# One program block for attention, experts and mixing, with fixed buffer homes and work of the next stage placed in the tail of the one ahead

## The edit

All stages share one program block, one set of PSUM banks and one pool of semaphores, which are no longer given back between stages. The buffers of the later stages have fixed homes: `bands`, `left` and `right` lie where `project` had `xn`, `t2` and its swapped and raw weight tiles, and hold the split queries, keys and values, then the split expert weights, then the split attention rows. Waits on single semaphores stand where the barriers stood. The loads and splits of the first key head run beside the shared expert. The scores that open the attention come right behind the shared expert on TensorE. The first expert's tokens are transposed 8 units before the attention ends, and the first two experts' gate and up weights are split on GpSimd in that tail. The first two row tiles of the mixing are split beside the last expert. Mixing uses four PSUM banks in place of two, and VectorE prepares tile t + 2 ahead of mixing tile t. In `project`, the shared rows are stored from ScalarE's queue, the wait for the bias parts comes behind the first products, and the six routing weights are computed ahead of the wait for the positions.

The lines @@ name the engine's program that the lines under them belong to.

```diff
-def project(nc, ins, d, keep):
+def project(nc, ins, d, keep, block):
...
+        p_t, p_p, p_v = (keep["psum"][:, a:b, :] for a, b in ((0, 2), (2, 6), (6, 8)))
-        block = ctx.enter_context(nc.Block())
...
@@ @block.sync
-            for t in range(NT):
-                sp.wait_ge(down_evicted, t + 1)
-                sp.dma_start(d["shared"][t * P:(t + 1) * P, :], row_out[:, t % 4, :]).then_inc(row_stored[t % 4], 16)
-            for k in range(4):
-                sp.wait_ge(row_stored[k], 16 * 8)
...
@@ @block.gpsimd
-            pool.wait_ge(scattered, 16 * NT * K)
...
@@ @block.scalar
                     nc.scalar.activation(row_out[:, t % 4, :], p_v[:, t % 2, :], ACT.Copy).then_inc(down_evicted, 1)
+                    act.wait_ge(down_evicted, t + 1)
+                    act.dma_start(d["shared"][t * P:(t + 1) * P, :], row_out[:, t % 4, :]).then_inc(row_stored[t % 4], 16)
...
@@ @block.vector
+            for k in range(K):
+                link(v.tensor_tensor(rc, hot(k), score, ALU.mult))
+                link(v.tensor_reduce(wk[:, k, :], rc, AX.X, ALU.add))
...
@@ @block.tensor
-                    pe.wait_ge(parts_ready, 1)
                 for c in range(NC):
                     three_passes(nc, out, xt_hi[:, c, a], xt_lo[:, c, a], wv_hi[:, c, :], wv_lo[:, c, :], c == 0, False)
+                if t == 0:
+                    pe.wait_ge(parts_ready, 1)
...
-def attend(nc, ins, d, keep):
+def attend(nc, ins, d, keep, block, early, parts, mlp):
...
+    OPENING = 8
...
+    q_hi, k_hi = keep["left"][:, :], keep["right"][:, 0:T]
+    q_lo, k_lo = band(2), band(3)
+    v_hi, v_lo = (band(k).rearrange("p (n c) -> p n c", c=HD) for k in range(2))
...
+    p_s, p_t, p_o = keep["psum"][:, 0:5, :], keep["psum"][:, 5:7, :], keep["psum"][:, 7, :]
...
             yield "unit", g, r, k
+            if not more and u == JU - OPENING:
+                yield ("experts",)
...
@@ @block.sync
+        sp.wait_ge(early["wv_ready"], 1)
+        for k in range(4):
+            sp.wait_ge(early["row_stored"][k], 16 * 4)
         with sp.Fori(0, KV) as j:
             for r in range(NG):
                 load(j, 0, r)
             for g, r in groups[NG:]:
                 load(j, g, r)
+        sp.wait_ge(early["scattered"], 16 * NT * K)
...
         for e in range(2):
+            sp.dma_start(mlp["gu_raw"][:, e, :, :], ins["wgu"][e]).then_inc(mlp["gu_loaded"][e], 16)
+        sp.wait_ge(bank_filled, JU * KV - HU + UNITS[0])
+        for e in range(2):
+            sp.dma_start(mlp["dn_raw"][:, e, :, :], ins["wdn"][e]).then_inc(mlp["dn_loaded"][e], 16)
...
@@ @block.gpsimd
+        pool.wait_ge(early["turned"], 4 * ROPED)
+        pool.wait_ge(early["shared_ready"], 2)
         with pool.Fori(0, KV) as j:
...
+        pool.wait_ge(early["xn_stored"], 16 * NG)
...
-            pool.wait_ge(rows_gathered, 64)
+        pool.wait_ge(scores_ready, JU * KV + SCORE_CREDIT)
+        for e in range(2):
+            whole = lambda m: m.rearrange("p c (u v) -> p (c u) v", v=P)
+            pool.wait_ge(mlp["gu_loaded"][e], 16)
+            nc.gpsimd.tensor_tensor(whole(mlp["gu_hi"][e]), whole(mlp["gu_raw"][:, e, :, :]),
+                                    ones.unsqueeze(1).to_broadcast([P, NC * 2 * I // P, P]), ALU.mult).then_inc(split_hi, 1)
+            pool.wait_ge(split_hi, 24 * KV + e + 1)
+            nc.gpsimd.tensor_tensor(mlp["gu_lo"][e], mlp["gu_raw"][:, e, :, :], mlp["gu_hi"][e].bitcast(F32),
+                                    ALU.subtract).then_inc(mlp["first_gu"], 1)
...
@@ @block.scalar
         head(0, True, begin=True)
+        for k in range(4):
+            act.wait_ge(early["row_stored"][k], 16 * 8)
         for_each_head(act, head)
-                act.wait_ge(out_stored[b], 16 + 16 * KV * len(groups) // 2)
...
@@ @block.vector
+        dve.wait_ge(early["down_psum"], NT)
...
@@ @block.tensor
+            def first_tokens():
+                pe.wait_ge(exp_done, JU * KV + SRING)
+                mlp["turn_tokens"](pe, 0, 0)
...
         head(0, True, begin=True)
+        pe.wait_ge(early["down_evicted"], NT)
         for_each_head(pe, head)
...
+    m["gu_hi"] = [wide(keep["left"][:, :]), wide(keep["right"][:, 0:T])]
+    m["gu_lo"] = [wide(band(2)), wide(band(3))]
+    m["dn_hi"], m["dn_lo"] = (band(k).rearrange("p (b i c) -> p b i c", b=2, i=NI) for k in range(2))
...
+    m["p_x"], m["p_gu"], m["p_y"] = (keep["psum"][:, a:b, :] for a, b in ((0, 2), (2, 6), (6, 8)))
...
+    def turn_tokens(pe, e, b):
+        pe.wait_ge(m["gathered"][b], 16 * (e - b) + 32)
+        if not (isinstance(e, int) and e == 0):
+            pe.wait_ge(m["et_ready"], e)
+        for c in range(NC):
+            for h in range(2):
+                x = (c % 2) * CAP + h * HALF
+                last = nc.tensor.transpose(p_x[:, c // 2, x:x + HALF], m["rows"][:, b, h, c * P:(c + 1) * P], ident)
+        last.then_inc(m["x_psum"], 1)
+    def round_tokens(act, e, b):
+        act.wait_ge(m["x_psum"], e + 1 + CR)
+        nc.scalar.activation(et[:, b, :, 0, :].rearrange("p (u v) n -> p u v n", u=2),
+                             p_x[:, :, 0:2 * CAP].rearrange("p u (v n) -> p u v n", v=2), ACT.Copy).then_inc(m["et_hi_ready"], 1)
+    def rest_of_tokens(dve, e, b):
+        dve.wait_ge(m["et_hi_ready"], e + 1)
+        quarters = lambda m: m.rearrange("p (u v) n -> p u v n", u=2)
+        nc.vector.tensor_tensor(quarters(et[:, b, :, 1, :]), p_x[:, :, 0:2 * CAP].rearrange("p u (v n) -> p u v n", v=2),
+                                quarters(et[:, b, :, 0, :]).bitcast(F32), ALU.subtract).then_inc(m["et_ready"], 1)
...
-def experts(nc, ins, d, keep):
+def experts(nc, ins, d, keep, block, early, attention, mlp, mix):
...
@@ @block.sync
-            for b in range(2):
-                sp.sem_inc(gu_loaded[b], 16)
-                sp.dma_start(dn_raw[:, b, :, :], ins["wdn"][b]).then_inc(dn_loaded[b], 16)
+        sp.wait_ge(*attention["bank_filled"])
+        sp.dma_start(wo_raw[:, :, :], ins["wo"][:, HEADS - 1:HEADS, :]).then_inc(wo_loaded, 16)
+        for b in range(2):
+            sp.wait_ge(mlp["first_gu"], b + 1)
+            load(2 + b, b)
+        sp.wait_ge(wo_ready, 1)
+        sp.dma_start(wo_raw[:, :, :], ins["wo"][:, 0:1, :]).then_inc(wo_loaded, 16)
...
@@ @block.scalar
-            weights(0, 0)
-            tokens(0, 0)
-            weights(1, 1)
+        act.wait_ge(*attention["pv_done"])
...
-            step(E - 1, 1, False, False)
+        lows(E - 1, 1)
+        gate(E - 1, 1)
+        mix["round_heads"](act, 0, 0)
+        evict(E - 2, 0)
+        store(E - 2, 0)
+        mix["round_heads"](act, 1, 1)
         evict(E - 1, 1)
         store(E - 1, 1)
...
@@ @block.tensor
-            tokens(0, 0)
+        pe.wait_ge(mlp["first_gu"], 1)
         gate_up(0, 0)
+        mlp["turn_tokens"](pe, 1, 1)
+        pe.wait_ge(*attention["out_ready"])
+        pe.wait_ge(mlp["first_gu"], 2)
...
+    m["o_hi"] = [by_head(keep["left"][:, :]), by_head(keep["right"][:, 0:T])]
+    m["o_lo"] = [by_head(keep["bands"][:, k, :]) for k in (2, 3)]
...
+    def round_heads(act, t, b):
+        act.wait_ge(m["o_loaded"][b], 8 * (t - b) + 16)
+        act.wait_ge(m["s_done"], t + 1)
+        nc.scalar.activation(m["o_hi"][b], m["o_raw"][:, b, :, :], ACT.Copy).then_inc(m["o_hi_ready"], 1)
...
-def combine(nc, ins, d, keep, out):
+def combine(nc, ins, d, keep, out, block, mlp, m):
...
-        p_s = ctx.enter_context(nc.psum_tensor("p_proj", [P, 2, 512], F32))
+    BANKS = 4
+    p_s = keep["psum"][:, 2:2 + BANKS, :]
...
@@ @block.gpsimd
         pool.wait_ge(cleared, 2)
+        for b in range(2):
+            pool.wait_ge(mlp["stored"][b], 16 * (E // 2) + 16)
...
@@ @block.scalar
-            with act.Fori(0, NT // 2) as i:
-                for b in range(2):
-                    tile(2 * i + b, b)
-                    gates(2 * i + b, b)
+        with act.Fori(0, NT // 2 - 1) as i:
+            for b in range(2):
+                m["round_heads"](act, 2 * i + b + 2, b)
+                gates(2 * i + b, b)
+        for b in range(2):
+            gates(NT - 2 + b, b)
...
@@ @block.vector
+        def step(t, q, ahead):
+            if ahead:
+                rest_of_heads(t + 2, q % 2)
+            blend(t, q % 2)
+            if ahead:
+                next_slots(t + 2, q % 2)
+            finish(t, q % 2, q)
-            for b in range(2):
-                v.memset(chosen[:, b, :, :], 0.0).then_inc(cleared, 1)
-            next_slots(0, 0)
-            next_slots(1, 1)
-            tile(0, 0, True)
-            with dve.Fori(0, NT // 2 - 2) as i:
-                tile(2 * i + 1, 1, True)
-                finish(2 * i, 0)
-                tile(2 * i + 2, 0, True)
-                finish(2 * i + 1, 1)
-            tile(NT - 3, 1, True)
-            finish(NT - 4, 0)
-            tile(NT - 2, 0, False)
-            finish(NT - 3, 1)
-            tile(NT - 1, 1, False)
-            finish(NT - 2, 0)
-            finish(NT - 1, 1)
```

(261 more changed lines are left out.)

1097 lines of the change are left out of this document (434 added, 663 removed).

## What the kernel has to compute

```python
    x = L0_attn_x                       # 1 x 2048 x 512
    xn = _layernorm(x, axis=-1)
    s = _L0_attn_ref(xn, ...)           # rope, causal softmax(q k / sqrt(16)) v, @ Wo + bo
    g = _silu(_L0_ffn_ref(xn, ...))
    x = x + s * g

        # _L0_ffn_ref, after the choice of 6 experts per token
        g = jnp.einsum('ech,eih->eci', xb, w_gate)
        u = jnp.einsum('ech,eih->eci', xb, w_up)
        inter = jax.nn.silu(g) * u
        yb = jnp.einsum('eci,ehi->ech', inter, w_down)
        ...
        si = jax.nn.silu(h @ sg.T) * (h @ su.T)
        si = jnp.clip(si, -SWIGLU_LIMIT, SWIGLU_LIMIT)
        shared = si @ sd.T
```

## Baseline

| what | value |
|---|---|
| median of 3 runs | 2023.84 us (2022.05 to 2029.07) |
| profiled execution, its own time | 2026.52 us |
| span of the profile | 2024.7 us |
| mean granted TensorE clock | 0.98 |
| TensorE busy | 1873.6 us (93%), 10050 matmuls |
| VectorE busy | 1476.2 us (73%) |
| ScalarE busy | 1145.8 us (57%) |
| GpSimd busy | 691.5 us (34%) |
| HBM | 119 GB/s over the span |

### Profiler output for the unedited kernel

One profiled execution on the slowest core, in us unless ns is written; L12 is line 12 of the kernel. 1 busy time (PEld: TensorE's weight loads), 2 busy tenths in 40 slices (PEclk: granted clock), 3 DMA queues, 4 the chain that ended last, 5 costly groups with the idle time before them and its releaser, 6 DMA issues. The chain is left out here.

```text
span 2024.7 us, 35431 instructions
## 1 busy us (share of the span) xinstructions
PE 1873.6 (93%) x10050; PEld 1557.3 (77%) x10050; DVE 1476.2 (73%) x2785; ACT 1145.8 (57%) x2414; POOL 691.5 (34%) x523
## 2 busy tenths in 40 slices
PE   4999989959999989999899999999997999978999
PEld 2678877847888878878778888788886889966777
DVE  6767777437877777888678787788876667655875
ACT  1345545236666657666567676667775677751221
POOL 1047721053111322110531114211103766738773
PEclk9999999979999999999999999999998999998999
DMA  5234323142131211221121212111314899967742
GB/s 205 100 115 125 115 98 109 51 127 58 44 88 40 55 48 48 74 63 38 49 53 50 82 38 61 45 53 27 100 32 151 292 319 310 311 215 242 269 164 93
DMA packets 139130, 230.52 MB, mean 114 GB/s; under 512 B 29921, under 2 KB 71009, under 8 KB 132456
## 3 DMA queue, kind: packets, MB, share of 16 engines
q1 hardware_dynamic: 63568, 141.41, 20.9%
q10 hardware_dynamic: 60568, 62.11, 10.2%
q0 software_dynamic: 14848, 25.26, 4.3%
HBM read 173.97 MB, written 67.31 MB: 119 GB/s over the span
## 5 line engine op out<-in xcount | busy, mean ns | idle before, releaser
L850 ACT ACTIVATE pt_hi<-p_tr 128x512 fp32r<-128x512 f32 (+3 forms) x640 | 342.4, 535 | 283.0 <-PE p_tr L1000 273.2
L932 DVE TENSOR_TENSOR pt_lo<-p_tr,pt_hi 128x512 fp32r<-128x512 f32 (+3 forms) x640 | 390.2, 610 | 121.4 <-ACT pt_hi L850 114.3
L836 ACT ACTIVATE prob<-p_s,row_min 128x512 f32<-128x512 f32 (+3 forms) x640 | 397.5, 621 | 83.6 <-DVE row_min L925 38.3
L1000 PE MATMUL p_tr<-cst,prob 128*128 128x128 f32 x2176 | 344.2, 273 | 6.9 <-issue 6.6
L1000 PEld LDWEIGHTS p_tr<-cst,prob 128*128 128x128 f32 x2176 | 271.2, 141 | 65.7 <-issue 7.6
L73 PE MATMUL p_o<-pt_hi,v_hi 128*128 128x512 f32 (+3 forms) x640 | 285.5, 446 | 36.5 <-DVE head_out L950 33.4
L764 POOL TENSOR_TENSOR q_hi<-pair_raw,cst 128x512 fp32r<-128x512 f32 x64 | 82.5, 1289 | 668.7 <-PE p_s L979 593.0
L908 DVE TENSOR_REDUCE chunk_min<-p_s 128x1 f32<-128x512 f32 (+1 forms) x384 | 251.6, 655 | 35.5 <-PE p_s L979 29.8
L977 PE MATMUL p_s<-k_hi,q_hi 128*128 128x512 f32 (+3 forms) x640 | 240.1, 375 | 24.8 <-POOL k_lo L767 14.1
L75 PE MATMUL p_o<-pt_hi,v_lo 128*128 128x512 f32 (+3 forms) x640 | 235.5, 368 | 0.0
L74 PE MATMUL p_o<-pt_lo,v_hi 128*128 128x512 f32 (+3 forms) x640 | 234.3, 366 | 0.0
(11 more groups left out here) (204 smaller groups left out, 3841.4 us busy)
## 6 DMA issues: line engine op xcount, KB each, us to landing
pair_raw<-in_wgu SPq DMA_DIRECT2D x32, 1024.0 KB, 7.7
qk_heads<-t SPq DMA_DIRECT2D x80, 256.0 KB, 2.5
pair_raw<-qk_heads SPq DMA_DIRECT2D x80, 256.0 KB, 3.3
inv_cols<-inverse_sums ACTq DMA_DIRECT2D x64, 256.0 KB, 3.2
o_heads<-head_out ACTq DMA_DIRECT2D x64, 256.0 KB, 2.4
pair_raw<-o_heads SPq DMA_DIRECT2D x16, 1024.0 KB, 5.9
dn_raw<-in_wdn ACTq DMA_DIRECT2D x30, 512.0 KB, 6.3
expert_rows<-rows_out ACTq DMA_DIRECT2D x32, 384.0 KB, 4.1
```

The source lines that it names most:

```text
L836: nc.scalar.activation(prob[:, at:at + w], p_s[:, m % SRING, 0:w], ACT.Exp, bias=row_min[:, row % NRING:row % NRING + 1], scale=-1.0, accu ...
L850: nc.scalar.activation(pt_hi[:, m % PRING, x:TG], p_t[:, m % TRING, x:TG], ACT.Copy)\
L932: v.tensor_tensor(pt_lo[:, m % PRING, x:TG], p_t[:, m % TRING, x:TG], pt_hi[:, m % PRING, x:TG].bitcast(F32), ALU.subtract).then_inc(pt_re ...
L1000: last = nc.tensor.transpose(p_t[:, m % TRING, i * P:(i + 1) * P], prob[:, at:at + P], ident)
```

## A guess before measuring

The prediction took TensorE to bound the kernel, busy 93% of the span. 48 us from the three borders and 2 us from the bias parts made 50 us, 2024 - 50 = 1974 us, between 1958 and 1996.

## Measured

Change in run time: +2.5%.

The changed kernel takes 2076.14 us (median of 4 runs, 2073.94 to 2078.21), the kernel before 2025.89 us in the same comparison: a ratio of 1.0249, with a 95% interval of 1.0225 to 1.0272. It is slower by 50 us, where 50 us less were forecast.

The account below looks back on a forecast made before the run.

Parts of the forecast that it names:

- What bounds the kernel: Whole kernel: TensorE bounds it, busy 93% of the span and seldom waiting inside the stages.
- the gaps at the borders: TensorE's waits before first scores, first expert and around the mixing's start: 14.1, 4.6 + 3.4 and 20.5 us, largely regained.
- the third border: Entry to the mixing, 20.5 us gap in two pieces before and inside it: 19 us plus 4 of clock regained.
- The clock at the borders: After the three gaps, granted clock 0.65, 0.52 and 0.55: about 2, 3 and 2 us lost, another 2 after second mixing gap.
- The bias parts: TensorE's 6.6 us wait for the bias parts: 2 us counted, since products moved ahead only meet the next wait sooner.
- The mixing: Mixing stage: gap of 20.5 us, as VectorE mixes tile 0 before preparing tile 1; 19 + 4 us expected back.
- The rival with the attention loop: Attention loop, 640 units: 0.1 us more each loses 64 us, giving 2038 us; chance of slower 0.03.
- the second border: Before the first expert, gaps of 4.6 + 3.4 us: 9 us plus 3 of clock expected back.
- The sum without the loop: Whole kernel: predicted gain of 50 us, from 2024 to 1974 us.
- the three borders with the wait behind the last: Before scores, first expert and mixing: 13 + 2, 9 + 3 and 19 + 4 us, less about 2, so 48 us.

## Looking back

### Why the prediction was wrong

The measured outcome has one main cause: a loop of waits in the mixing stage, made by the new order there. VectorE splits tile t+2 before it mixes and finishes tile t; the load that this split needs stands in SyncE's queue behind the store of result t-1; and that result is finished behind the split of tile t+1. One turn takes 17.6 to 21 us where TensorE needs 11.8 us for a tile. The mixing took 297.0 us in place of 199.3 us, while everything ahead of it had become 48.9 us shorter; 97.7 - 48.9 = 48.8 us is what the span grew by. With only the load issued ahead of the store the kernel took 1971.9 us in place of 2076.1; with only VectorE's split placed behind the result, 1982.9; with only the new order put into the kernel before, that one rose from 2026.9 to 2127.2, and its mixing took 296.9 us; with five of the six multiply-adds of each tile left out (3.9 us of a turn), the changed kernel came to 2021.2.

**What bounds the kernel, and the gaps at the borders: right.** TensorE's waits where one block ended and the next began were on the path, and the change removed them. The scores start 26.0 us earlier than before, 17.2 of them gained between the shared expert's first matmul and the scores, where 15 were forecast; the experts gain 13.7 us more, where 12 were forecast. At the third border the wait of 13.8 us is gone, but the mixing gains only 9.2 us on the start of the experts: these, from their first product to the mixing or the gap ahead of it, took 271.7 us in place of 267.1. With the load moved ahead they took 265.2 us, and the mixing gained 15.7.

**The clock at the borders: right.** Before, the granted clock averaged 0.65 and 0.52 in the 10 us stretches behind the first two gaps, mixtures with much time at the lower level of 1.2 GHz. In the kernel after it is 1.00 in the 10 us stretches in which scores and experts begin, but 0.83 in the one behind the latter and in the one in which the mixing begins, so not all of the loss is gone.

**The bias parts: too small.** 2 us were counted for the wait that moved behind the first products. The rotated projections begin 5.4 us earlier, and the shared expert behind them 8.8 us; the cause of the further 3.4 us is open.

**The mixing: this step failed.** The prediction gave the third border 19 + 4 us, on the ground that VectorE no longer mixes tile 0 before it prepares tile 1. For the rest of the stage it had no term: it put the new order's effect there at nothing, without a reason, as if TensorE went on at the 11.5 us a tile of before. But the order that removes the wait of tile 1 is repeated at every tile, and it moved the split, the first link behind the load, ahead of the work that releases the next load. In the kernel before, the load of tile t+2 stood behind the store of result t-1 as well, but that result was finished behind the split and mixing of tile t, so that one round served two tiles: 2.3 + 4.7 + 1.4 us of split, mixing and result, 1.7 until the load is issued, 5.9 to land and 1.9 of rounding, 17.9 us against 2 x 11.5 us of matmuls. It fitted with about 5 us to spare, which the totals of TensorE's waits do not show. In the kernel after, the same round serves one tile. Adding its durations along the order of each queue gives it: 2.3 + 4.7 + 0.6 + 1.4 us of split, mixing, gate and result, about 1.7 us until the load is issued, 7.6 us until it is used, 1.9 us of rounding, 20.2 us in all; the turn measured 20.3. The sum could be had ahead of the run, from the kernel before and the diff: with the 5.9 us that a load took to land there it is 18.5 us, well above 11.5.

**The rival with the attention loop: it did not happen.** It supposed 0.1 us more for each of 640 units. From the first to the last scores went 1076.1 us before and 1071.0 us after. To the first product of expert 0 it was 1111.3 and 1097.6 us, the gain at the second border included.

**The sum without the loop: nearly right.** With the load issued ahead, the kernel takes 1971.9 us where 1974 were predicted. The failure is one stage. That the total comes so near is in part luck: by the starting times, the three borders with the wait behind the last gave 45.6 us where 48 were forecast, and what lies ahead of the shared expert gave 9.5 us where 2 were.

**The lower clock in the mixing is a symptom.** The granted clock averages 0.78 from 1850 to 1900 us of the changed kernel, and the matmuls of a tile take about 15 us there (20.3 less the wait of 5.2) in place of 11.8. In the turn that starts at 1935.9 us, after 5.2 us of idle time, TensorE first begins a matmul every 0.43 us and from 1942.7 us on one every 0.23. It looks like a second loss, but TensorE is in no link of the loop. With the load moved ahead the clock in the same stretch is 1.00. The Trainium skill, TensorE: Matmul & The Clock Gate, Part 1, describes the gate as two levels set by how busy the array was; by that rule, the trace agrees: the clock falls where the array idles and returns when it is kept busy.

**Where the queue comes in.** The Trainium skill, Perfetto Trace Analysis, DMA Optimizations, says that, above all where there are loops, it may make sense to give loads to one issuing engine and stores to another. By that rule, this trace agrees: a load that needed nothing of result t was held by the store of result t in the same queue. Moving it ahead within the queue was enough; a second queue was not tried.

### What to carry to other kernels

When an order inside a loop is changed, walk one whole turn of it: from each wait to what releases it, through the program order of every engine and every DMA queue, and count how many tiles one round serves. Compare that sum with the bounding engine's time per tile; a row of total waits shows what does not fit now, not how much room is left where it fits. A load queued behind a store inherits everything that the store waits for, so place loads by when their buffer is free, not beside the store of the same turn.

### What the runs showed beside this

- The attention rows (1 MB a tile) landed after a median of 7.2 us in the changed kernel and in the kernel before with the new order alone, 6.9 us with the load moved ahead and 5.9 us before. The turns that took 17.6 us had a faster load: issued at 1964.24, used at 1969.41, 5.2 us later. In the loop this jitter goes straight into the time; with the load moved ahead the tiles start 11.8 us apart whatever it is.
- A tile of the mixing at full clock takes 11.8 us in the changed kernel and with the load moved ahead, and 11.5 us in the kernel before, with the same 49 matmuls. That is about 4 us over the stage, and its cause is open.
- The end also grew: in the changed kernel the last result is added at 2070.33, 9 us behind the last matmul (2061.13), since the last tiles are mixed one after the other once the late split is done, with a wait of 2.3 us for expert rows among them. From the first matmul of the last tile to the end went 25.4 us, against 15.6 before. With the load moved ahead the last tile starts at 1951.4 and the span ends at 1969.6.
